# Mixture-of-experts feed forward: biases added in PSUM, the shared expert computed first, and GpSimd's preparations spread over three gaps between masks

## The chip, the cores and the metric

One NeuronCore of a Trainium2 chip runs the whole program in one launch. The metric is device time in microseconds (us). Engines are PE (TensorE, matrix products), ACT (ScalarE), DVE (VectorE), POOL (GpSimd) and SP (SyncE, which issues DMAs).

## The reference

`x` is 2048 tokens of 128 numbers. Eight residual layers are added to it in turn: causal attention with a latent and rotary parts (16 heads), a feed forward, a chunked linear memory, the same feed forward again, linear attention, and three more. Only the feed forward changes:

```python
x1 = x @ sw1.T + sb1;  x2 = x @ sw2.T + sb2                  # shared expert, 64 hidden
sh = ln(silu(x1) * x2, s_ln_g, s_ln_b)
shared_out = sh @ sw3.T + sb3
x_moe = x[index_b, index_t]                                  # 256 chosen tokens
expert_scores = sigmoid(x_moe @ eg_w.T + eg_b)               # 8 experts, best one taken
h1 = einsum('md,ehd->meh', x_moe, ew1) + eb1; h2 = einsum('md,ehd->meh', x_moe, ew2) + eb2
z = ln(silu(h1) * h2, sel_ln_g, sel_ln_b)
out_all = einsum('meh,edh->med', z, ew3) + eb3
final = shared_out.at[index].set(shared_out[index] * shared_w + expert_out * expert_w)
```

## The kernel before, in words

Each engine has its own instruction list, written out by hand; semaphores order them. Tokens lie on 128 partitions as 16 tiles, worked in G = 4 groups of four tiles. Between layers `ln_follow` adds a layer's output to `x` and normalises it on DVE (`stats` L140, `mv` L144, `xn` L150; POOL gives the root, L165 and L168), PE transposes `xn` (L194) and ACT copies that to `xnT` (L215).

**The attention.** `UNITS` are 160 units (g, qb, kt): head group g, block qb of 512 queries, tile kt of 128 keys, 4(qb+1) tiles to a block. For each unit PE makes scores (L633), ACT takes the exponential (L451), DVE clips it (L538), POOL masks it (L391) where kt >= 4 qb, and PE multiplies by the values two units later (L648), which waits for clip and mask. POOL so has work in the last four units of each block and nothing in the others. `prepare(n)`, called after a unit's masks, puts the feed forward's preparations into such gaps on POOL's list: after unit (1, 2, 11) `ffn_rows_gpsimd` and `ffn_tokens_gpsimd` (they wait for the 13 loads of `ffn_load` on SP), and in g = 3 `ffn_onehots_gpsimd` (L829 to L833), which builds the 0/1 matrices `f_gt` (gather) and `f_gm` (scatter).

**The feed forward**, run as layer 2 (rep 0) and layer 4 (rep 1). While `xn` arrives PE gathers the chosen tokens (L1050, into bank 4). Then:
- PE: shared hidden values (L1059, banks 0 to 3), gate (L1065, L1066), hidden values of all experts (L1071), 12 matmuls that only keep PE busy (L200).
- DVE adds the biases to each (L926, L994, L996), ACT takes Silu from the sum (L890, L898) and two small Exp between (L893, L895), DVE multiplies, takes moments (L934, L938, L1003, L1007), subtracts means (L1013, L1024) and scales (L1017, L1031).
- POOL takes the roots (L876 for the shared expert, L882 for the chosen tokens), each with an add before it and a product behind it.
- PE turns and multiplies the chosen tokens (L1086, L1096), then the shared ones (L1080), and puts three products per tile into one open sum: shared (L1107) and two scatters (L1108, L1109). DVE adds each group to `x` (L1035).
- Only in rep 0: POOL counts which tokens are chosen (`ffn_notin_gpsimd`, L843 to L848) once `f_onehot` and `dve_done` allow, PE folds a bias (L1045), DVE scales the third weights (L854) and counts repeats (L864, L865).

## Time and profile before

| | us |
|---|---|
| median of 3 runs (lowest, highest) | 1351.13 (1350.3, 1352.79) |
| the profiled execution | 1351.99 |
| its span, first to last instruction | 1350.3 |
| PE, DVE, ACT, POOL busy | 1249.2, 926.4, 719.2, 505.7 |

The mean granted TensorE clock was 0.958. A granted clock of 1.00 is 2.4 GHz, 0.50 is 1.2 GHz. Rows of the timeline give start, duration, engine, line, operation, `xN` merged instructions, and in brackets the idle time before and what ended it. An fp32 matmul shows as two records.

### The profile page before, as it was taken

Reading aid. Unit: us, or ns where it says so; the run is one execution under the profiler, and the core shown is the slowest. Engines: PE = TensorE matmul, PEld = TensorE weight load, DVE = VectorE, ACT = ScalarE, POOL = GpSimd, SP = SyncE. Lnnn points to the kernel's source line nnn. Section 1 sums busy time; section 2 is a strip of 40 time slices with the busy share of each in tenths; the row PEclk is TensorE's granted clock in tenths of the full one; section 3 lists DMA queues with packets and bytes.
Section 4 is the critical chain, followed back from the end, with each engine's and each line's share of the span. In section 5 each row is a group of like instructions: output and inputs, shape, how many; then the busy total and the mean of one; then the engine's idle time right before and its main releaser. Section 6 shows DMA issues by size and latency. Waiting matters only on the chain.

```text
span 1350.3 us, 22495 instructions
## 1 busy us (share of the span) xinstructions
PE 1249.2 (93%) x8522; PEld 882.6 (65%) x8522; DVE 926.4 (69%) x2148; ACT 719.2 (53%) x1085; POOL 505.7 (37%) x527
## 2 busy tenths in 40 slices
PE   7988989999787989899999999899997899999998
PEld 4222222222456857678888888778775899987886
DVE  6788767768685768865656666576665566667665
ACT  4888978969422226633333323355554443365554
POOL 5123252157343436422332223255554000055554
PEclk9899989979798989899999999999998999999999
DMA  3052815000010003100000000111100000103200
GB/s 75 24 79 63 125 47 72 0 2 1 3 38 1 1 1 134 36 1 1 1 1 2 2 2 2 64 63 64 63 1 1 1 0 1 64 12 116 71 9 16
DMA packets 18732, 42.54 MB, mean 32 GB/s; under 512 B 4352, under 2 KB 9696, under 8 KB 17120
## 3 DMA queue, kind: packets, MB, share of 16 engines
q1 hardware_dynamic: 17776, 40.90, 12.1%
q8 instruction: 67, 1.10, 0.3%
q10 hardware_dynamic: 848, 0.21, 0.1%
q14 instruction: 41, 0.34, 0.1%
HBM read 35.20 MB, written 5.90 MB: 30 GB/s over the span
## 4 chain that ended last, share of the span: by engine, by line
PE 68%; DVE 15%; ACT 6%; POOL 4%; issue 4%; SPq 2%; DMA 1%; POOLq 0%; ACTq 0%; DVEq 0%
PE pair L1848 12%; PE pair L2009 6%; PE pair L1646 4%; PE pair L648 4%; PE pair L2215 4%; ACT arena L451 4%; PE pair L1680 4%; PE pair L633 3%; PE pair L2188 3%; PE pair L1614 2%; PE pair L1722 2%; PE pair L1668 2%; PE pair L1705 2%; PE pair L1710 2%; PE pair L1686 2%
## 5 line engine op out<-in xcount | busy, mean ns | idle before, releaser
L451 ACT ACTIVATE arena<-pair 128x1024 f32<-128x1024 f32 (+3 forms) x320 | 260.0, 958 | 47.1 <-PE pair L633 46.5
L538 DVE TENSOR_SCALAR arena<-arena 128x1024 f32<-128x1024 f32 (+3 forms) x320 | 204.7, 659 | 69.2 <-ACT arena L451 66.6
L1848 PE MATMUL pair<-rounded 128*128 128x512 f32 x864 | 222.0, 393 | 0.0
L1919 POOL TENSOR_TENSOR arena<-arena 128x512 f32<-128x512 f32 x128 | 165.4, 1293 | 129.1 <-ACT arena L1858 128.2
L1848 PEld LDWEIGHTS pair<-rounded 128*128 128x128 f32 x864 | 161.4, 189 | 34.1 <-ACT arena L1858 0.4
L648 PE MATMUL pair<-arena 128*9 128x512 f32 (+3 forms) x1280 | 156.0, 562 | 11.1 <-POOL arena L391 10.5
L1875 DVE TENSOR_TENSOR pair<-pair,arena 128x512 f32<-128x512 f32 x144 | 100.3, 697 | 93.9 <-POOL arena L1919 89.6
L633 PEld LDWEIGHTS pair<-rounded 36*128 36x128 f32 x640 | 56.3, 196 | 147.3 <-ACT arena L451 102.0
L633 PE MATMUL pair<-rounded 36*128 36x512 f32 (+1 forms) x640 | 131.3, 471 | 15.5 <-DVE rounded L527 4.5
L1428 POOL TENSOR_TENSOR arena<-arena 128x512 f32<-128x512 f32 x64 | 80.2, 1284 | 158.3 <-ACT rounded L1464 150.2
L1858 ACT ACTIVATE arena<-pair 128x512 f32<-128x512 f32 x144 | 86.0, 597 | 95.5 <-PE pair L1848 94.9
L2009 PE MATMUL pair<-rounded 128*128 128x512 f32 x432 | 122.7, 393 | 10.8 <-DVE rounded L1880 10.8
L391 POOL TENSOR_SCALAR_AFFINE_SELECT arena<-arena 128x256 f32<-128x256 f32 x128 | 64.3, 529 | 174.6 <-DVE arena L538 174.5
L1865 ACT ACTIVATE rounded<-pair 128x512 fp32r<-128x512 f32 x144 | 86.2, 599 | 43.9 <-DVE pair L1875 35.8
L1463 ACT ACTIVATE arena<-pair 128x512 f32<-128x512 f32 x64 | 39.8, 622 | 125.5 <-PE pair L1646 125.5
L2009 PEld LDWEIGHTS pair<-rounded 128*128 128x128 f32 x432 | 80.1, 188 | 32.0 <-DVE rounded L1880 16.0
L1880 DVE TENSOR_TENSOR rounded<-pair,rounded 128x512 fp32r<-128x512 f32 x144 | 97.9, 680 | 0.2
L165 POOL TENSOR_SCALAR ve<-mv 128x4 f32<-128x4 f32 x32 | 7.5, 234 | 219.5 <-DVE mv L144 219.4
L2215 PE MATMUL pair<-arena 128*128 128x128 f32 x512 | 67.6, 279 | 1.0 <-DVE arena L2117 1.0
L1544 DVE TENSOR_TENSOR rounded<-pair,rounded 128x512 fp32r<-128x512 f32 x64 | 44.0, 690 | 33.8 <-ACT rounded L1464 33.7
L1646 PE MATMUL pair<-xnT,arena 128*128 128x128 f32 x512 | 62.5, 282 | 3.0 <-DVE arena L1514 3.0
L2215 PEld LDWEIGHTS pair<-arena 128*128 128x128 f32 x512 | 62.7, 191 | 3.4 <-DVE arena L2117 1.4
(335 smaller groups left out, 2208.2 us busy)
## 6 DMA issues: line engine op xcount, KB each, us to landing
arena<-combine SPq DMA_DIRECT2D x32, 512.0 KB, 6.0
rounded<-split_parts SPq DMA_DIRECT2D x36, 192.0 KB
arena<-in_G_w SPq DMA_DIRECT2D x3, 1152.0 KB, 10.4
split_parts<-rounded SPq DMA_DIRECT2D x8, 384.0 KB, 3.7
split_parts<-rounded SPq DMA_DIRECT2D x8, 192.0 KB, 2.2
x<-in_x SPq DMA_DIRECT2D x4, 256.0 KB, 4.3
arena<-in_C_wqkT SPq DMA_DIRECT2D x1, 1024.0 KB, 4.8
arena<-in_C_wnat SPq DMA_DIRECT2D x1, 1024.0 KB, 4.8
```

The costliest lines, as they stand in the source:

```text
L451: act.activation(pring[:, r % 6, :, c:NB], home[m][:, :, c:NB], ACT.Exp, scale=float(1.0 / np.sqrt(np.float32(DQK)))).then_inc(a_exp, 1)
L538: dve.tensor_scalar(pring[:, r, :, c:NB], pring[:, r, :, c:NB], 1.0 / top, top, ALU.max, ALU.min).then_inc(a_clip, 1)
L633: ins = pe.matmul(home[m][:, i, c:NB], stack[g % 2][1][rows, h, P * kt:P * (kt + 1)], stack[g % 2][0][rows, h, NB * qb + c:NB * (qb + 1)], ...
L648: ins = pe.matmul(bank[6 + j % 2][32 * head:32 * head + DH + 1, c:NB], vpad[:, kt, 4 * g + head, :], pring[:, r % 6, head % 2, c:NB], star ...
L1646: ins = pe.matmul(bank[i][:, P * j:P * (j + 1)], c_as[:, 4 * i + j, :], xnT[:, xtile(t)])
L1848: ins = pe.matmul(bank[mm % 2] if a == 0 else bank[2 + mm % 4], source[:, GI * e + P * i:GI * e + P * (i + 1)], xr[:, v, NB * b:NB * (b + ...
L1865: act.activation(g_hh[:, mm % 4, 0, :], bank[2 + mm % 4], ACT.Copy).then_inc(g_hi, 1)
L1875: dve.tensor_tensor(bank[2 + mm % 4], bank[2 + mm % 4], g_s[:, mm % 3, :], ALU.mult).then_inc(g_mul, 1)
L1880: dve.tensor_tensor(g_hh[:, mm % 4, 1, :], bank[2 + mm % 4], g_hh[:, mm % 4, 0, :].bitcast(F32), ALU.subtract).then_inc(g_lo, 1)
L1919: pool.tensor_tensor(g_s[:, mm % 3, :], g_s[:, mm % 3, :], weights_of(rep, b)[:, e - 1, :], ALU.mult).then_inc(g_sw, 1)
L2009: ins = pe.matmul(bank[6 + b % 2], source[:, GI * e + P * i:GI * e + P * (i + 1)], g_hh[:, mm % 4, v, :], start=(m == begins[b] and q == 0 ...
L2215: ins = pe.matmul(bank[6 + t % 2][:, 0:P], d_pT[:, i, P * q:P * (q + 1)], d_v[:, 4 * i + q, :], start=(i == 0 and q == 0), stop=(i == 3 an ...
```

## The change

Biases: the two hidden biases are split into bfloat16 parts, one part on row 0, the next on 64, a third on 96; a bfloat16 matmul with ones on those three rows (`f_rows`) opens each PSUM sum with the bias, and ACT and DVE then read PSUM itself. Means: the third weights are multiplied once by `f_mid` (identity minus 1/64), so no mean is subtracted later. Order: the shared expert is finished first and its sums left open; the scatters of the chosen tokens are added to them half by half. A first Silu of one column stands ahead of layers 2 and 4 on ACT. `ffn_prepare_vector` keeps only its last line, and `ffn_counts_vector` runs after the gate.

```diff
-            pool.wait_ge(dve_done, 1)
+            pool.wait_ge(ln_xn, 8)
...
+        def ffn_biases_gpsimd(pool):
...
+            for at in (64, 96):
+                c(pool.tensor_copy(f_bt[at:P], f_b12[at:P]))
+                c(pool.tensor_tensor(f_b12[at:P], f_b12[at:P], f_bt[at:P], ALU.subtract))
+        def ffn_weights_gpsimd(pool):
...
+            c(pool.tensor_copy(f_bt, f_b12))
+            c(pool.tensor_copy(f_bb, f_bt))
+            c(pool.memset(f_rows, 0.0))
+            for at in (0, 64, 96):
+                ins = pool.memset(f_rows[at:at + 1, :], 1.0)
+            c(ins)
+            c(pool.memset(f_mid, 0.0))
+            for i in range(2):
+                ins = pool.memset(f_mid[FH * i:FH * (i + 1), FH * i:FH * (i + 1)], -1.0 / FH)
+            c(ins)
+            c(pool.tensor_tensor(f_mid, f_mid, ident[:, :], ALU.add))
+            for kt in range(5):
+                ins = pool.tensor_scalar(f_w3[:, kt, :], f_w3raw[:, kt, :], f_gcol[:, kt:kt + 1], None, ALU.mult)
+            ins.then_inc(f_scaled, 1)
+            pool.wait_ge(f_scaled, 1)
         def ffn_prepare_vector(dve):
...
-            dve.wait_ge(f_onehot, 1)
...
+            dve.wait_ge(f_fold, 3)
...
+        def ffn_centred_scalar(act, part):
+            if part == 0:
+                act.wait_ge(f_fold, 1)
+                act.activation(f_w3[:, 0:4, :], bank[5][:, :].rearrange("p (k n) -> p k n", k=4), ACT.Copy
+                               ).then_inc(f_fold, 1)
+            else:
+                act.wait_ge(f_fold, 3)
+                act.activation(f_w3[0:FH, 4, :], bank[5][0:FH, 0:P], ACT.Copy).then_inc(f_fold, 1)
         def ffn_counts_vector(dve):
...
+            pool.tensor_tensor(f_rs, f_rv, mhalf[:, 0:T], ALU.pow).then_inc(f_rstd, 1)
...
+                pool.wait_ge(f_rstd, 3 * rep + 1 + m)
+                pool.tensor_tensor(f_rsm[:, m], f_rvm[:, m], mhalf[:, 0:NE + 1], ALU.pow).then_inc(f_rstd, 1)
         def ffn_scalar(act, rep):
...
             for g in range(G):
-                act.wait_ge(f_hsb, 4 * rep + g + 1)
...
+                act.wait_ge(f_hs, 4 * rep + g + 1)
+                act.activation(f_sg[:, 4 * g:4 * g + 4, :],
+                               bank[g][:, :].rearrange("p (t a h) -> p t a h", t=4, a=2)[:, :, 0, :], ACT.Silu
...
             act.wait_ge(f_lg, 2 * rep + 1)
+            for m in range(2):
+                act.wait_ge(f_hid, 4 * rep + 2 * m + 1)
+                act.activation(f_sm[:, m, NE], bank[5 - m][:, 256:256 + FH], ACT.Silu)
+                act.activation(f_sm[:, m, 0:NE], bank[2 * m][:, :].rearrange("p (e h) -> p e h", e=NE), ACT.Silu
+                               ).then_inc(f_silu, 1)
             act.activation(f_sc[:, 1], f_sc[:, 0], ACT.Exp, scale=-1.0).then_inc(f_ex, 1)
             act.wait_ge(f_lg, 2 * rep + 2)
             act.activation(f_sc[:, 12, :, 0:2], f_sc[:, 11, :, 0:2], ACT.Exp).then_inc(f_ex, 1)
...
+            for g in range(G):
...
+            for m in range(2):
+                act.wait_ge(f_zturn, 2 * rep + m + 1)
+                act.activation(f_zT[:, 0:4, P * m:P * (m + 1)],
+                               bank[4 + 2 * m][:, :].rearrange("p (k n) -> p k n", k=4), ACT.Copy)
+                act.activation(f_zT[0:FH + NE + 1, 4, P * m:P * (m + 1)], bank[5 + 2 * m][0:FH + NE + 1, 0:P], ACT.Copy
+                               ).then_inc(f_zc, 1)
+                act.wait_ge(f_mo, 2 * rep + m + 1)
+                act.activation(f_moe[:, m, :], bank[5 + 2 * m][:, P:2 * P], ACT.Copy).then_inc(f_moc, 1)
...
             for g in range(G):
-                dve.wait_ge(f_hs, 4 * rep + g + 1)
...
+                dve.wait_ge(f_silu, 6 * rep + g + 1)
+                dve.tensor_tensor(f_u[:, 4 * g:4 * g + 4, :], f_sg[:, 4 * g:4 * g + 4, :],
+                                  bank[g][:, :].rearrange("p (t a h) -> p t a h", t=4, a=2)[:, :, 1, :], ALU.mult
...
             def shared_sums(t0, t1):
...
+                    dve.bn_aggr(f_mv[:, t, :], f_st[:, t, :])
+            def moe_sums(n0, n1):
+                for n in range(n0, n1):
+                    dve.bn_stats(f_stm[:, n, :], f_um[:, n // (NE + 1), n % (NE + 1), :])
+            def moe_moments(n0, n1):
+                for n in range(n0, n1):
+                    dve.bn_aggr(f_mvm[:, n, :], f_stm[:, n, :])
+            def moe_times(m):
+                dve.wait_ge(f_hid, 4 * rep + 2 * m + 2)
+                dve.wait_ge(f_silu, 6 * rep + 4 + m + 1)
+                dve.tensor_tensor(f_um[:, m, NE], f_sm[:, m, NE], bank[5 - m][:, 256 + FH:256 + 2 * FH], ALU.mult)
+                dve.tensor_tensor(f_um[:, m, 0:NE], f_sm[:, m, 0:NE],
+                                  bank[2 * m + 1][:, :].rearrange("p (e h) -> p e h", e=NE), ALU.mult).then_inc(f_hmb, 1)
+                dve.wait_ge(f_hmb, 2 * rep + m + 1)
+            def moe_variances(m):
+                dve.tensor_scalar(f_rvm[:, m], f_mvm[:, (NE + 1) * m:(NE + 1) * (m + 1), 1], EPS, None,
+                                  ALU.add).then_inc(f_stat, 1)
+            def moe_scaled(m):
+                dve.wait_ge(f_rstd, 3 * rep + 2 + m)
+                c(dve.tensor_tensor(f_fac[:, m], f_rsm[:, m], sc[:, FAC, m], ALU.mult))
+                dve.tensor_tensor(f_z[:, m, 0:FH * (NE + 1)].rearrange("p (e h) -> p e h", h=FH), f_um[:, m],
+                                  f_fac[:, m].unsqueeze(2).broadcast_to([P, NE + 1, FH]), ALU.mult)
...
             def r(ins, work, t0, t1):
...
+            if rep == 0:
+                ffn_counts_vector(dve)
+            dve.wait_ge(f_hsb, 4 * rep + G)
+            shared_sums(0, T)
             dve.wait_ge(f_ex, 2 * rep + 1)
...
+            r(dve.reciprocal(sc[:, SIG], sc[:, 2]), shared_moments, 0, 4)
...
+              shared_moments, 12, T)
...
+            dve.tensor_scalar(f_rv, f_mv[:, :, 1], EPS, None, ALU.add).then_inc(f_stat, 1)
+            moe_times(0)
+            r(dve.tensor_reduce(sc[:, 8, :, 0], sc[:, 7, :, 0:NE], AX.X, ALU.max), moe_sums, 0, 3)
...
+            moe_variances(0)
...
+            c(dve.tensor_tensor(f_rsn, f_rs, f_notin, ALU.mult))
...
             for g in range(G):
...
+                dve.tensor_tensor(f_sh[:, ts, 0:FH], f_u[:, ts, :], f_rsn[:, ts].unsqueeze(2).broadcast_to([P, 4, FH]),
...
+            moe_times(1)
+            dve.wait_ge(f_ex, 2 * rep + 2)
...
+            moe_variances(1)
+            moe_scaled(0)
+            moe_scaled(1)
             for g in range(G):
...
         def ffn_gather(pe, rep, g):
             if rep == 0 and g == 0:
-                pe.wait_ge(f_w, 13 * 16)
+                pe.wait_ge(f_scaled, 1)
+                for kt in range(4):
+                    ins = pe.matmul(bank[5][:, P * kt:P * (kt + 1)], f_mid, f_w3[:, kt, :])
+                ins.then_inc(f_fold, 1)
+                pe.wait_ge(f_onehot, 1)
+            if rep == 0 and g == 1:
+                pe.wait_ge(f_fold, 2)
+                pe.matmul(bank[5][0:FH, 0:P], f_mid[0:FH, 0:FH], f_w3[0:FH, 4, :])
...
-                pe.wait_ge(f_onehot, 1)
...
             for g in range(G):
...
+                pe.matmul(bank[g][:, :], f_rows, f_bb[:, :, NE, :].unsqueeze(1).broadcast_to([P, 4, 2, FH]),
+                          start=True, stop=False)
...
+                    ins = pe.matmul(bank[g][:, P * i:P * (i + 1)], xnT[:, xtile(4 * g + i)], f_w12[:, :, NE, :],
+                                    start=False, stop=(i == 3))
...
-                pe.wait_ge(f_fold, 2)
+                pe.wait_ge(f_fold, 5)
...
+                pe.matmul(bank[5 - m][:, 256:384], f_rows, f_bb[:, :, NE, :], start=True, stop=False)
+                ins = pe.matmul(bank[5 - m][:, 256:384], f_xm[:, P * m:P * (m + 1)], f_w12[:, :, NE, :],
+                                start=False, stop=True)
...
+                    pe.matmul(bank[2 * m + a][:, :], f_rows, f_bb[:, a, 0:NE, :], start=True, stop=False)
+                    pe.matmul(bank[2 * m + a][:, :], f_xm[:, P * m:P * (m + 1)], f_w12[:, a, 0:NE, :],
+                              start=False, stop=True).then_inc(f_hid, 1)
+            fill(pe, 8, bank[6])
             def turn_shared(g):
...
+            def shared_out(g):
+                pe.wait_ge(f_sT, 4 * rep + g + 1)
+                pe.wait_ge(f_hmb, 2 * rep + g // 2 + 1)
+                for i in range(4):
+                    t = 4 * g + i
+                    pe.matmul(bank[g][:, P * i:P * (i + 1)], f_shT[0:FH + 1, P * t:P * (t + 1)], f_w3[0:FH + 1, 4, :],
+                              start=(i == 0), stop=False)
+            def turn_chosen(m):
...
+                    pe.transpose(bank[4 + 2 * m][:, P * kt:P * (kt + 1)], f_z[:, m, P * kt:P * (kt + 1)], ident[:, :])
+                pe.transpose(bank[5 + 2 * m][0:FH + NE + 1, 0:P], f_z[:, m, 4 * P:], ident[:, :]).then_inc(f_zturn, 1)
+            def chosen_out(m):
+                pe.wait_ge(f_zc, 2 * rep + m + 1)
+                for kt in range(5):
...
+                    ins = pe.matmul(bank[5 + 2 * m][:, P:2 * P], f_zT[0:rows, kt, P * m:P * (m + 1)],
+                                    f_w3[0:rows, kt, :], start=(kt == 0), stop=(kt == 4))
+                ins.then_inc(f_mo, 1)
+            def scatter(m, g):
+                pe.wait_ge(f_moc, 2 * rep + m + 1)
+                for i in range(4):
+                    t = 4 * g + i
+                    ins = pe.matmul(bank[g][:, P * i:P * (i + 1)], f_gm[:, m, P * t:P * (t + 1)], f_moe[:, m, :],
+                                    start=False, stop=(m == 1 and i == 3))
+                if m == 1:
+                    ins.then_inc(f_out, 1)
             turn_shared(0)
             turn_shared(1)
...
             turn_shared(2)
+            shared_out(0)
...
+            for g in range(1, G):
+                shared_out(g)
+            turn_chosen(0)
+            chosen_out(0)
+            scatter(0, 0)
+            turn_chosen(1)
+            scatter(0, 1)
+            chosen_out(1)
+            scatter(0, 2)
+            scatter(0, 3)
             for g in range(G):
...
+                scatter(1, g)
...
+        f_mid = arena.take(P)
+        f_rows = arena.take(P, dtype=BF16)
...
             def prepare(n):
...
-                if (g, qb, kt) == (1, 2, 11):
+                if (g, qb, kt) == (2, 1, 7):
                     ffn_rows_gpsimd(pool)
+                if (g, qb, kt) == (2, 2, 11):
+                    pool.wait_ge(a_mask, masks_to[n])
+                    ffn_biases_gpsimd(pool)
+                    ffn_weights_gpsimd(pool)
+                if (g, qb, kt) == (3, 1, 7):
                     ffn_tokens_gpsimd(pool)
...
-                if k + 1 not in (4, 5, 7):
+                if k + 1 in (1, 3):
+                    act.activation(first[:, :], mhalf[:, 0:1], ACT.Silu)
+                if k + 1 == 1:
+                    for g in range(G):
+                        ln_group_scalar(act, 1, g)
+                        if g in (0, 2):
+                            ffn_centred_scalar(act, g // 2)
+                elif k + 1 not in (4, 5, 7):
```

POOL's list in the attention, behind unit (1, 2, 11). L391 are masks, two to a masked unit. Before:

```order
L391 AFFINE_SELECT arena<-arena 128x2x128 x32
L807 IOTA arena 128x16
L808 CAST arena<-arena 128x16
L809 CAST arena<-arena 128x516
L811 TENSOR_SCALAR arena<-arena 128x258
L812 TENSOR_SCALAR arena<-arena 128x258
L813 TENSOR_TENSOR arena<-arena 128x258
L814 TENSOR_SCALAR arena<-arena 128x258
L815 TENSOR_TENSOR arena<-arena 128x258
L816 TENSOR_SCALAR arena<-arena 128x258
L817 TENSOR_TENSOR arena<-arena 128x258
L818 TENSOR_SCALAR arena<-arena 128x258
```

The tokens' three instructions follow (L822 to L824), then the masks of (1, 3, 12). After, these eleven stand between the masks of (2, 1, 7) and (2, 2, 8), the tokens' three behind (3, 1, 7) ahead of eight one-hots, and behind (2, 2, 11) stands a new block, whose last rows are five scalings of the third weights (L879):

```order
L391 AFFINE_SELECT arena<-arena 128x2x128 x8
L861 CAST arena<-arena 64x1152
L862 TENSOR_TENSOR arena<-arena 64x1152
L861 CAST arena<-arena 32x1152
L862 TENSOR_TENSOR arena<-arena 32x1152
L867 CAST arena<-arena 128x1152
L868 COPY arena<-arena 128x1152
L869 MEMSET arena 128x128
L871 MEMSET arena 1x128 x3
L873 MEMSET arena 128x128
L875 MEMSET arena 64x64 x2
L877 TENSOR_TENSOR arena<-arena,ident 128x128
```

So behind (1, 2, 11) POOL's list now goes from masks to masks.

ACT's list in a feed forward, from the copy of the gathered tokens. Before:

```order
L887 ACTIVATE arena<-pair 128x256
L890 ACT_TABLE_LOAD
L890 ACTIVATE arena<-arena 128x256 x4
L893 ACT_TABLE_LOAD
L893 ACTIVATE arena<-arena 128x18
L895 ACTIVATE arena<-arena 128x2x2
L898 ACT_TABLE_LOAD
L898 ACTIVATE arena<-arena 128x576 x2
```

After:

```order
L919 ACTIVATE arena<-pair 128x256
L922 ACTIVATE arena<-pair 128x256 x4
L928 ACTIVATE arena<-pair 128x64
L929 ACTIVATE arena<-pair 128x512
L928 ACTIVATE arena<-pair 128x64
L929 ACTIVATE arena<-pair 128x512
L931 ACT_TABLE_LOAD
L931 ACTIVATE arena<-arena 128x18
L933 ACTIVATE arena<-arena 128x2x2
```

One table load is left there, between the last Silu and the first Exp.

PE's list behind the hidden values of the experts. Before:

```order
L200 MATMUL pair<-ident 128x512 x12
L1086 MATMUL pair<-ident,arena 128x128 x4
L1088 MATMUL pair<-ident,arena 73x128
L1086 MATMUL pair<-ident,arena 128x128 x4
L1088 MATMUL pair<-ident,arena 73x128
L1080 MATMUL pair<-ident,arena 65x128 x8
L1096 MATMUL pair<-arena 128x128 x10
L1080 MATMUL pair<-ident,arena 65x128 x8
L1107 MATMUL pair<-arena 128x128
```

After:

```order
L200 MATMUL pair<-ident 128x512 x8
L1118 MATMUL pair<-ident,arena 65x128 x12
L1126 MATMUL pair<-arena 128x128 x4
L1118 MATMUL pair<-ident,arena 65x128 x4
L1126 MATMUL pair<-arena 128x128 x12
L1132 MATMUL pair<-ident,arena 128x128 x4
L1133 MATMUL pair<-ident,arena 73x128
L1139 MATMUL pair<-arena 128x128 x5
L1147 MATMUL pair<-arena,rounded 128x128 x4
```

Before, the chosen tokens' transposes and products came first and the 48 products into the open sums last; now the 16 shared products come before anything that waits for the chosen tokens.

## Rows read from the trace of the kernel before

**Rows 1.** Timeline of POOL from 155 to 320 us: start, us, instruction, idle before.

```profile
160.97 0.41 POOL L391 TENSOR_SCALAR_AFFINE_SELECT arena<-arena 128x256 f32<-128x256 f32 x1 [16.25 <-DVE arena L538]
...
179.30 0.15 POOL L807 IOTA arena<- 128x16 int32 x1 [13.43 <-DMA arena<-in_F_itc]
...
194.86 2.20 POOL L391 TENSOR_SCALAR_AFFINE_SELECT arena<-arena 128x256 f32<-128x256 f32 x6
...
202.59 0.41 POOL L391 TENSOR_SCALAR_AFFINE_SELECT arena<-arena 128x256 f32<-128x256 f32 x1 [2.61 <-DVE arena L538]
...
219.12 3.59 POOL L391 TENSOR_SCALAR_AFFINE_SELECT arena<-arena 128x256 f32<-128x256 f32 x6 [10.44 <-DVE arena L538]
...
240.05 0.41 POOL L391 TENSOR_SCALAR_AFFINE_SELECT arena<-arena 128x256 f32<-128x256 f32 x1 [16.24 <-DVE arena L538]
...
268.52 0.41 POOL L391 TENSOR_SCALAR_AFFINE_SELECT arena<-arena 128x256 f32<-128x256 f32 x1 [23.57 <-DVE arena L538]
...
275.00 0.41 POOL L391 TENSOR_SCALAR_AFFINE_SELECT arena<-arena 128x256 f32<-128x256 f32 x1 [1.58 <-DVE arena L538]
...
295.51 0.41 POOL L391 TENSOR_SCALAR_AFFINE_SELECT arena<-arena 128x256 f32<-128x256 f32 x1 [10.50 <-DVE arena L538]
...
300.39 12.77 POOL L829 TENSOR_SCALAR rounded<-arena 128x256 fp32r<-128x256 f32 x8
316.65 0.41 POOL L391 TENSOR_SCALAR_AFFINE_SELECT arena<-arena 128x256 f32<-128x256 f32 x1 [3.49 <-DVE arena L538]
```

**Rows 2.** Timeline of PE from 190 to 200 us.

```profile
195.77 1.89 PE L648 MATMUL pair<-arena 128*9 128x512 f32 x8 [5.00 <-POOL arena L391]
```

**Rows 3.** Timeline of POOL from 463 to 500 us.

```profile
480.99 2.93 POOL L876 TENSOR_TENSOR arena<-arena,mhalf 128x16 f32<-128x16 f32 x1
...
490.31 2.28 POOL L882 TENSOR_TENSOR arena<-arena,mhalf 128x9 f32<-128x9 f32 x1
```

**Rows 4.** Timeline of DVE from 403 to 505 us.

```profile
421.87 0.69 DVE L1035 TENSOR_TENSOR x<-pair,x 128x512 f32<-128x512 f32 x1 [7.34 <-PE pair L1109]
...
484.01 1.24 DVE L1003 BATCH_NORM_STATS2 arena<-arena 128x6 f32<-128x64 f32 x9
485.28 0.71 DVE L1007 BATCH_NORM_AGGREGATE arena<-arena 128x2 f32<-128x6 f32 x9
...
503.91 0.69 DVE L1035 TENSOR_TENSOR x<-pair,x 128x512 f32<-128x512 f32 x1 [7.24 <-PE pair L1109]
```

**Rows 5.** Chain of waits from 370 to 383 us: start, us, what.

```profile
372.82 4.42 issue
377.25 4.72 DVE xn L150 x3
```

**Rows 6.** Timeline of POOL from 370 to 386 us.

```profile
372.71 4.53 POOL L843 TENSOR_TENSOR arena<-rounded 128x2048 f32<-128x2048 f32 x1
```

**Rows 7.** Timeline of PE from 376 to 490 us.

```profile
382.01 0.85 PE L194 MATMUL pair<-ident,xn 128*128 128x128 f32 x4 [3.42 <-DVE xn L150]
382.65 3.42 PE L1050 MATMUL pair<-rounded,xn 128*128 128x256 f32 x8
...
469.64 3.73 PE L1059 MATMUL pair<-arena,xnT 128*128 128x128 f32 x32
...
477.54 10.46 PE L200 MATMUL pair<-ident 128*128 128x512 f32 x24
```

**Rows 8.** Busy time in a stretch: us, each engine's busy time, granted clock, DMA.

```profile
277.00:293.00 16.00, 16.00 (x78) 4.74 (x70) 8.91 (x21) 8.86 (x12) 6.47 (x10) 0.50 0.01 2
```

**Rows 9.** Timeline of DVE from 178 to 196 us.

```profile
183.19 0.69 DVE L538 TENSOR_SCALAR arena<-arena 128x1024 f32<-128x1024 f32 x1 [0.22 <-ACT arena L451]
```

**Rows 10.** Timeline of ACT from 463 to 500 us.

```profile
474.57 1.28 ACT L893 ACT_TABLE_LOAD   x1
...
481.95 0.68 ACT L898 ACTIVATE arena<-arena 128x576 f32<-128x576 f32 x1 [1.87 <-DVE arena L996]
```

**Rows 11.** Chain of waits from 500 to 516 us.

```profile
511.92 0.45 PE pair L194 x4
```

157 lines of the change are left out of this document (33 added, 124 removed).

## The prediction

> **What bounds the kernel now.** I read the windows and the chain of waits first, to see which engine ends each stretch, then the timeline of the engine that the chain names. In the attention ACT sets the pace, and POOL matters only when its masks are late. That happens once: POOL comes to the rows' work after unit (1, 2, 11), waits 13.43 us for the last index load, until 179.30, and reaches the masks of (1, 3, 12) at 194.86 [rows 1]; PE stands 5.00 us for them [rows 2]. One head group later the same masks follow an idle time of 23.57 us on POOL [rows 1]. In the feed forwards DVE is the spine, with roots on POOL in it (2.93 us for 16 columns, 2.28 for 9 [rows 3]), and the end is a PE stretch of 48 products, for which DVE stands 7.34 and 7.24 us [rows 4]. At the start of the first feed forward something else is in the chain: the last normalisation, four `xn` instructions, costs 4.42 + 4.72 us [rows 5] while POOL counts the chosen tokens, with a first instruction of 4.53 us [rows 6]. PE idles 3.42 us for it and then takes 3.42 us for its gather [rows 7].
>
> **Attention.** From the first mask of (1, 2, 8) to that of (2, 1, 4) the kernel takes 219.12 - 160.97 = 58.15 us; the same stretch one group on takes 295.51 - 240.05 = 55.46 [rows 1]. The second has no late mask, yet PE ran at 1.2 GHz from 277 to 293 (granted 0.50, PE busy all 16 us [rows 8]). So removing the stall is worth 2.7 us if the clock falls at the change of head group as it did there, and up to (202.59 - 160.97) - (275.00 - 240.05) = 6.7 us if what follows keeps the pace that followed the stall. The two changes of head group are then alike (no rotary or compact work in either), so I take the near row: **2.7**, ends 0 and 6.7.
>
> What must fit into the gaps: the rows' and the tokens' fourteen instructions took 194.86 - 179.30 = 15.6 us together; the gap behind (2, 1, 7) has 16.24 us of idle POOL before 240.05, and only the rows' eleven go there [rows 1]. The tokens' three (15.6 x 3/14 = 3.3 us) go ahead of the eight one-hots of 12.77 us, behind which POOL still idles 3.49 us [rows 1]. The new block after (2, 2, 11) has 23.57 us. Its price isn't in the trace; its bounds: six passes over 1152 elements, at the pace of the 2048-element add 4.53 x 1152/2048 = 2.5 us each [rows 6], are 15 us if copies cost as much as adds, 10 at half; the five scalings of 128 elements lie between half and all of a one-hot of 256 (12.77/8 = 1.6 us [rows 1]), 4 to 8 us; eight short instructions 1 to 3 us. That is 15 to 26 us; I take 19. Cover is 4.6 us, and beyond it each microsecond is one of late masks. While POOL works for 2.5 us at a time a clip on DVE can come late; PE takes the values two units behind the scores, so I cost that at 0, at worst 1.
>
> The one-hots took 1.6 us each beside clips that leave DVE 0.22 us of 0.91 [rows 1, 9], and the next mask followed on an idle POOL. The `xn` rows look different: four cost 9.1 us beside one POOL add and its successors [rows 5, 6]. The Trainium skill (SBUF — State Buffer, Who interferes with whom) says that a DVE instruction in a two-port mode and a GpSimd instruction exclude each other for their whole length; by it the second pair of rows is what one expects and the first is not, and what it would do to the new block is the second rival.
>
> **First feed forward, entry.** With the count waiting for `ln_xn` 8 the four `xn` take about 1.0 us and PE becomes the late one: it was free at 382.01 - 3.42 = 378.59 [rows 7]. It has five fp32 matmuls of 128 columns more (the centring): 3.73/32 = 0.117 us a record [rows 7], at most, at full clock, twice that at half, so 1.1 to 2.3 us; I take 1.6. Transposes start at 380.2 instead of 382.01, gain 1.8. With no idle time and no low clock the gather of the last group should take half of its 3.42 and the transposes 0.2 less; that is 1.7 to 1.9. Together **3.5** (2 to 5).
>
> **Both feed forwards, from the shared hidden values (H) to the first add to `x`.** Before, in rep 1: 469.64 to 503.91, 34.3 us [rows 4, 7]. In rep 0 the repeat counts, 1.6 us of DVE, stand in it too, 35.9. After:
> - PE: 16 matmuls 3.7, four bias openings of 512 bfloat16 columns (an estimate: a quarter of an fp32 matmul, two records of 10.46/24 = 0.44 us [rows 7], 0.22) 0.9, gate 1.0, three hidden products with their openings 3 x 1.1, and 0.2 to land: H + 9.1.
> - ACT: Silu over 64 and 512 columns 0.9 (0.68 for 576 [rows 10] and a second start), table load 1.28 [rows 10], Exp 0.2: H + 11.5 = E. The load now stands behind both Silus and DVE idles some 3 us for it; in rep 0 that idle time hides the counts.
> - DVE from E: 16 aggregates at 0.71/9 = 0.08 [rows 4] and seven small ones, 2.2; a product out of PSUM 0.9; nine sums 1.24, nine aggregates 0.71 [rows 4], small ones 0.7; scaled `f_sh` 1.6: E + 7.3. POOL's root of 2.93 us [rows 3] lies beside the middle of this. The second half costs 0.9 + 1.24 + 0.71 + 0.7, then the first `f_z` 1.1: E + 12. An add, a product and their links leave POOL's part; the last root (2.28 [rows 3]) ends at E + 13.1, beside that `f_z`.
> - PE meanwhile makes the shared products. Then per half five transposes 0.75, copies 0.9, five products 1.3, a copy 0.3; with scatters in the gaps the first sum closes 9.8 us after the first `f_z`.
>
> Total 11.5 + 12 + 9.8 = 33.3 us. Rep 1 gains 1.0, rep 0 **2.6**. The likely error of this sum is 2 us either way in each.
>
> **Behind the first add.** Sums then close 0.9 us apart (eight records of 0.112) instead of 2.7 (24), and DVE, with 2.0 us for the first group and 2.9 for the others, is the late one: rep 0 gains the 0.7 that DVE idled, **0.7**. In rep 1 PE's transposes for the linear attention began at 511.92, behind its last product [rows 11], so PE set the start. Now they wait for `xn`: first add at 469.64 + 33.3 = 502.9, two groups' adds and moments and one normalisation 5.0, 507.9. Gain **4.0**, the 1.0 contained in it.
>
> **Sum.** 2.7 + 3.5 + 2.6 + 0.7 + 4.0 = 13.5 us. Against the profiled execution's 1351.99 that is 1338.5; the median is 0.86 lower, so **1338**. A measurement of this kernel tells 0.2%, 2.7 us, from no change.
>
> **Rivals.**
> 1. *Better on every count*: 6.7 in the attention, 5 at the entry, 2 more in each feed forward: 1351.1 - 23 = 1328. For: the low clock at the change of head group came without a long stall. Against: a sum forgets small handoffs.
> 2. *POOL's new block is late (slower).* Place: masks of (2, 3, 12). If clips and POOL excluded each other wholly, POOL would have 0.22 us of 0.91 [rows 9], and 14 us of work would take 58; the masks would be 34 late, 1338 + 34 = 1372. It makes the kernel slower from 23.6 + 13.5 = 37 us of block on. Against it stand the one-hots [rows 1]. By the skill's rule this is the time.
> 3. *PE's tail at 1.2 GHz.* PE waits in small gaps for `f_sh` and copies; 16 transposes and 16 products, 5 us, take 10 and each feed forward gives back 3; with nothing from the attention: 1351.1 - 13.5 + 6 + 2.7 = 1346.
> 4. *It doesn't do what it says*: the late Exp, with DVE idle ahead of it, and clips behind POOL's adds give back all, 1350.
>
> **Chances.** Forecast (1333 to 1342) 0.59; rival 1 0.12; rival 3 (1342 to 1349) 0.20; rival 4 0.05; rival 2 0.04. The range 1331 to 1347 leaves out rivals 2 and 4, the end of 3 and half of 1. Faster by over 0.2% 0.91 (forecast, 1, 3), within 0.05 (4), slower 0.04 (2).
>
> **What would show it.** Masks of (1, 3, 12) behind an idle POOL, no PE wait of microseconds there, and the granted clock at the next head group. POOL's block, from the first cast of the biases to the last scaling, below 23.6 us. The last four `xn` of the first feed forward in 1 us, the count behind them. One table load per feed forward, between Silu and Exp, with DVE idle ahead of it. The first transposes of the linear attention waiting for `xn`. What would make it wrong: a mask late in head group 2, PE at 1.2 GHz while the shared sums are made, or a first add to `x` later than H + 35.

## The result and the profile after

| | before | after |
|---|---|---|
| median of the runs compared (lowest, highest), us | 1351.33 (1346.48, 1355.99) | 1346.32 (1339.07, 1351.56) |
| ratio to before, 95% interval | | 0.9962 (0.9945 to 0.9978) |
| the profiled execution, its span, us | 1351.99, 1350.3 | 1346.62, 1344.8 |
| mean granted clock | 0.958 | 0.957 |

Faster by 5.0 us (3.0 to 7.4 by the interval), where 13.1 were forecast for the median. 1346.32 lies inside the range of 1331 to 1347, at its edge, and outside the forecast's own 1333 to 1342.

I cut both profiled executions at the same events and compare the pieces:

| from, to | before | after | change |
|---|---|---|---|
| start to first mask of (1,2,8) | 160.97 | 163.91 | +2.94 |
| (1,2,8) to (2,1,4) | 58.15 | 51.30 | -6.85 |
| (2,1,4) to (2,2,8) | 20.93 | 21.00 | +0.07 |
| (2,2,8) to (2,3,12): the new block | 28.47 | 34.81 | +6.34 |
| (2,3,12) to (3,1,4): change of head group | 26.99 | 22.82 | -4.17 |
| (3,1,4) to (3,2,8): tokens, one-hots | 21.14 | 22.74 | +1.60 |
| (3,2,8) to (3,3,12) | 28.48 | 32.36 | +3.88 |
| (3,3,12) to the first output product of the attention, L692 | 11.21 | 11.21 | 0 |
| L692 to the first add to `x`, rep 0 | 65.53 | 58.06 | -7.47 |
| that add to the shared hidden values of rep 1 | 47.77 | 47.27 | -0.50 |
| those to the first add, rep 1 | 34.27 | 32.90 | -1.37 |
| that add to the first 512-column product of layer 5 | 11.05 | 9.59 | -1.46 |
| that product to the end | 835.34 | 836.83 | +1.49 |

The feed forwards gave 7.47 + 0.50 + 1.37 + 1.46 = 10.8 us, as much as the prediction's 13.5 - 2.7. The attention gave nothing: L692 begins 3.81 us later, where 2.7 earlier were forecast. The first row, 2.94 of these 3.81, has nothing of the change in it: the granted clock was 0.91 from 80 to 100 and from 120 to 140 us, and 1.00 before. The last 1.49 is the final store: at the last transposes the gain still stood at 7.3 us (1346.16 before, 1338.87 after), of which 5.5 are left at the end of the span.

Two places in the attention are new. First GpSimd's timeline of the changed kernel behind the masks of (2,2,11); columns as in [rows 1]:

```profile
241.19 1.14 POOL L861 CAST arena<-arena 64x1152 bf16<-64x1152 f32 x1
242.41 2.69 POOL L862 TENSOR_TENSOR arena<-arena 64x1152 f32<-64x1152 f32 x1
245.17 1.49 POOL L861 CAST arena<-arena 32x1152 bf16<-32x1152 f32 x1
246.74 2.70 POOL L862 TENSOR_TENSOR arena<-arena 32x1152 f32<-32x1152 f32 x1
...
257.15 5.75 POOL L879 TENSOR_SCALAR arena<-arena 128x128 f32<-128x128 f32 x5
...
271.02 0.41 POOL L391 TENSOR_SCALAR_AFFINE_SELECT arena<-arena 128x256 f32<-128x256 f32 x1 [8.13 <-DVE arena L538]
```

The block takes 241.19 to 262.90, 21.7 us, and 8.13 us of idle time follow: it is in time. Beside it, clips one by one on DVE, the waits of PE, and windows (busy time of PE, PEld, DVE, ACT and POOL, then the granted clock):

```profile
242.84 2.81 DVE L538 TENSOR_SCALAR arena<-arena 128x1024 f32<-128x1024 f32 x1
245.58 1.63 DVE L538 TENSOR_SCALAR arena<-arena 128x1024 f32<-128x1024 f32 x1
247.13 2.86 DVE L538 TENSOR_SCALAR arena<-arena 128x1024 f32<-128x1024 f32 x1
...
245.80 1.90 PE L648 MATMUL pair<-arena 128*9 128x512 f32 x8 [1.52 <-DVE arena L538]
250.05 1.89 PE L648 MATMUL pair<-arena 128*9 128x512 f32 x8 [1.20 <-DVE arena L538]
...
244.00:247.00 3.00, 1.48 (x10) 0.16 (x8) 3.00 (x2) 2.47 (x3) 2.85 (x3) 0.72 0.02 5
247.00:250.00 3.00, 1.85 (x8) 0.50 (x4) 3.00 (x3) 1.53 (x2) 2.94 (x2) 0.50 0.00 0
250.00:253.00 3.00, 2.95 (x14) 0.93 (x14) 3.00 (x3) 0.41 (x1) 2.88 (x3) 0.50 0.00 0
```

A clip takes 0.69 us elsewhere [rows 9]. The one that starts at 242.84, behind the start of the first subtraction, ends at 245.65, 0.55 us after it; the one at 247.13 ends at 249.99, 0.55 after the second. PE stands 2.7 us for them, and its clock is at 1.2 GHz until about 256. Of the 6.34 us lost, 2.7 are the stall; the rest I put down to that clock.

The second place is the tokens, ahead of the one-hots. GpSimd, and PE behind it:

```profile
298.49 0.98 POOL L829 IOTA arena<- 128x1024 int32 x1
299.54 1.40 POOL L830 CAST arena<-arena 128x1024 f32<-128x1024 int32 x1
301.03 1.09 POOL L831 TENSOR_SCALAR arena<-arena 128x2 f32<-128x2 f32 x1
302.22 14.40 POOL L836 TENSOR_SCALAR rounded<-arena 128x256 fp32r<-128x256 f32 x8
316.58 2.88 POOL L391 TENSOR_SCALAR_AFFINE_SELECT arena<-arena 128x256 f32<-128x256 f32 x6
...
317.99 1.90 PE L648 MATMUL pair<-arena 128*9 128x512 f32 x8 [1.90 <-POOL arena L391]
...
320.00:324.00 4.00, 4.00 (x24) 1.07 (x24) 0.59 (x2) 1.72 (x4) 2.68 (x5) 0.50 0.00 0
324.00:328.00 4.00, 4.00 (x28) 1.26 (x24) 3.38 (x5) 3.82 (x6) 4.00 (x4) 0.50 0.00 0
```

There is no idle time ahead of the masks at 316.58, where GpSimd idled 3.49 us before [rows 1]. PE waits 1.90 us for them, and then runs at 1.2 GHz with no idle time.

The feed forward's own rows: the last `xn` of the entry, the last transposes (at 382.01 before [rows 7]) and the first shared hidden product of rep 0, and rep 1 with its first add ([rows 4] has it at 503.91) and the first products of layer 5.

```profile
376.59 1.11 DVE L150 TENSOR_SCALAR xn<-x,mv,rstd 128x128 f32<-128x128 f32 x4 [0.47 <-POOL rstd L168]
383.15 0.60 PE L194 MATMUL pair<-ident,xn 128*128 128x128 f32 x4
...
385.31 0.38 PE L1090 MATMUL pair<-arena 128*128 128x512 bf16 x1
...
465.48 0.38 PE L1090 MATMUL pair<-arena 128*128 128x512 bf16 x1
498.38 0.69 DVE L1061 TENSOR_TENSOR x<-pair,x 128x512 f32<-128x512 f32 x1 [8.65 <-PE pair L1147]
503.34 0.66 PE L194 MATMUL pair<-ident,xn 128*128 128x128 f32 x4 [2.32 <-DVE xn L150]
507.20 1.12 PE L194 MATMUL pair<-ident,xn 128*128 128x128 f32 x4 [3.21 <-DVE xn L150]
507.97 4.69 PE L1672 MATMUL pair<-rounded 128*128 128x512 f32 x12
```

The same shared hidden product in the kernel before:

```profile
385.91 3.73 PE L1059 MATMUL pair<-arena,xnT 128*128 128x128 f32 x32
```

### The profile page after: what moved, and what is told of

It reads as the page before. It is cut to its first block, busy times and chain, and to the rows that moved or that the text cites. A ratio compares the mean times of both kernels' runs of the same rounds, so it can differ in the third digit from the quotient of the medians.

```text
span 1344.8 us, 22525 instructions
## 1 busy us (share of the span) xinstructions
PE 1246.7 (93%) x8534; PEld 880.3 (65%) x8536; DVE 910.7 (68%) x2127; ACT 716.1 (53%) x1089; POOL 523.0 (39%) x534
## 3 DMA queue, kind: packets, MB, share of 16 engines
q8 instruction: 68, 1.11, 0.4%
## 4 chain that ended last, share of the span: by engine, by line
PE 70%; DVE 13%; ACT 8%; issue 4%; POOL 4%; POOLq 0%; ACTq 0%; DVEq 0%
PE pair L1906 12%; PE pair L2067 6%; ACT arena L451 5%; PE pair L648 5%; PE pair L1704 4%; PE pair L2273 4%; PE pair L633 4%; PE pair L1738 4%; PE pair L2246 3%; PE pair L1672 2%; PE pair L1780 2%; PE pair L1726 2%; PE pair L1763 2%; PE pair L1768 2%; PE pair L1744 2%
## 5 line engine op out<-in xcount | busy, mean ns | idle before, releaser
L538 DVE TENSOR_SCALAR arena<-arena 128x1024 f32<-128x1024 f32 (+3 forms) x320 | 211.9, 683 | 65.5 <-ACT arena L451 62.9
L648 PE MATMUL pair<-arena 128*9 128x512 f32 (+3 forms) x1280 | 158.4, 570 | 11.4 <-POOL arena L391 8.3
L391 POOL TENSOR_SCALAR_AFFINE_SELECT arena<-arena 128x256 f32<-128x256 f32 x128 | 65.8, 541 | 166.3 <-DVE arena L538 166.3
L648 PEld LDWEIGHTS pair<-arena 128*9 128x9 f32 x1280 | 19.6, 89 | 70.0 <-DVE arena L538 38.4
## 6 DMA issues: line engine op xcount, KB each, us to landing
arena<-in_G_w SPq DMA_DIRECT2D x3, 1152.0 KB, 11.4
```

The source lines that it names most:

```text
L538: dve.tensor_scalar(pring[:, r, :, c:NB], pring[:, r, :, c:NB], 1.0 / top, top, ALU.max, ALU.min).then_inc(a_clip, 1)
L648: ins = pe.matmul(bank[6 + j % 2][32 * head:32 * head + DH + 1, c:NB], vpad[:, kt, 4 * g + head, :], pring[:, r % 6, head % 2, c:NB], star ...
```

## The experiments

My theory was that both new places in the attention cost what the table shows, the tokens through late masks and the block through held clips. The rival was that the clock falls somewhere in each execution, and that these two profiles only caught it at other places. What all kernels measured stands in one table: the ratio to the kernel before, and from each one's profiled execution the lengths of stretches, named by their ends' masks. The profiled execution is one of many and not always near the median (k5's, 1343.25 us, is its slowest, k4's, 1338.3, among its fastest), so a stretch shows a mechanism and the ratio shows what it is worth. At full clock and with no wait the four stretches of the attention are 28.5, 21.2, 20.9 and 28.5 us.

| kernel | ratio, interval (median, runs) | (2,2,8)-(2,3,12) | to (3,1,4) | to (3,2,8) | to (3,3,12) | L692 to add |
|---|---|---|---|---|---|---|
| before | 1 | 28.47 | 26.99 | 21.14 | 28.48 | 65.53 |
| after | 0.9962, 0.9945-0.9978 (1346.3, 20) | 34.81 | 22.82 | 22.74 | 32.36 | 58.06 |
| k1 | 0.9974, 0.9950-0.9997 (1348.6, 12) | 31.28 | 21.22 | 22.74 | 30.21 | 63.97 |
| k7 | 0.9943, 0.9919-0.9967 (1343.0, 12) | 28.55 | 22.74 | 20.93 | 28.47 | 63.43 |
| k2 | 0.9910, 0.9882-0.9937 (1340.0, 10) | 28.66 | 26.99 | 22.95 | 32.79 | 53.46 |
| k3 | 0.9888, 0.9852-0.9925 (1334.9, 5) | 36.04 | 21.25 | 20.93 | 28.48 | 53.46 |
| k3 again | 0.9899, 0.9858-0.9940 (1335.7, 6) | 34.76 | 22.82 | 20.92 | 28.49 | 53.46 |
| k4 | 0.9939, 0.9915-0.9964 (1344.3, 12) | 37.28 | 21.24 | 22.74 | 28.05 | 58.42 |
| k8 | 0.9945, 0.9923-0.9966 (1344.6, 12) | 34.34 | 21.26 | 22.73 | 31.24 | 58.07 |
| k5 | 0.9893, 0.9859-0.9927 (1336.3, 6) | 30.65 | 25.32 | 22.44 | 28.48 | 56.12 |
| k9 | 0.9926, 0.9898-0.9955 (1341.6, 6) | 36.64 | 24.15 | 20.93 | 28.49 | 53.47 |
| k11 | 0.9881, 0.9856-0.9907 (1335.4, 6) | 34.85 | 22.80 | 20.94 | 28.48 | 53.47 |
| k6 | 0.9947, 0.9924-0.9971 (1343.2, 12) | 35.05 | 22.82 | 20.93 | 28.47 | 60.50 |
| k10, one execution | (1341.6; before, median 1352.5) | 30.35 | 20.95 | 20.93 | 28.48 | 63.58 |
| k12, one execution | (1356.5; before, 1353.5) | 43.32 | 21.25 | 20.93 | 28.48 | 63.94 |

### Where the tokens stand: k1, k7, k3

k1 is the kernel before with two calls moved; k7 differs in the tokens' place.

```diff
-                if (g, qb, kt) == (1, 2, 11):
+                if (g, qb, kt) == (2, 1, 7):
                     ffn_rows_gpsimd(pool)
+                if (g, qb, kt) == (3, 1, 7):    # k7: (2, 2, 11)
                     ffn_tokens_gpsimd(pool)
```

> The kernel before with one edit: GpSimd's rows are prepared behind the masks of unit (2,1,7) and its tokens ahead of the one-hots of (3,1,7), as in the changed kernel; no feed-forward edit and no new block. Theory A (the stall at 195 us is removed in full, and the tokens make the masks of (3,2,8) late): the stretch from the first mask of (1,2,8) to that of (2,1,4) falls from 58.2 us to about 51.5; the masks of (3,2,8) come directly behind the one-hots with no idle time, and the stretch behind them to the first mask of (3,3,12) takes 30 to 33 us instead of 28.5; in all 1 to 5 us less than the kernel before. Rival B (the tokens are covered, as the prediction had it): the same first stretch, the last one stays at 28.5 us, in all 6 to 7 us less. Rival C (the stall's time comes back as clock): nothing gained, within 1 us of before.

> The kernel before with the rows behind (2,1,7) and the tokens behind (2,2,11); against k1 only the tokens' place differs. Theory A (tokens ahead of the one-hots make the masks of (3,2,8) late): those masks have 3 us or more of idle GpSimd ahead of them, the two stretches from (3,1,4) to (3,3,12) take 49.4 to 49.8 us together instead of k1's 52.95; in all 2 to 5 us less than k1. Rival B (k1's 3.5 us there were chance): within 1 us of k1.

k1's masks of (3,2,8) follow the one-hots directly, with 22.74 and 30.21 us, 52.95 together, in the last two stretches; k7 has 3.49 us of idle GpSimd ahead of them and 49.40. The stall at 195 us is gone in both: 28.48 us from the first mask of (1,2,8) to that of (1,3,12), where before had 33.89. k7 gains 7.7 us (4.5 to 11), k1 3.5 (0.4 to 6.8). The medians are 5.6 us apart; the ratios, 4.2, with intervals that overlap. Theory A holds in both by the masks, and by the totals as far as these tell.

k3 is the changed kernel with the tokens behind the weights' block instead.

```diff
                     ffn_weights_gpsimd(pool)
-                if (g, qb, kt) == (3, 1, 7):
                     ffn_tokens_gpsimd(pool)
```

> The changed kernel with the tokens (an iota, a cast and a small one, 3.5 us) directly behind the weights' block of (2,2,11), where GpSimd was idle for 8.1 us before its next mask, instead of ahead of the one-hots of (3,1,7). Theory A (the late masks of (3,2,8) lower the clock behind them): the stretch (3,2,8) to (3,3,12) falls from 32.4 us to about 28.5 and the one ahead of it from 22.7 to about 21.2; in all 3 to 5.5 us less than the changed kernel, 8 to 10.5 less than before. Rival B (the clock falls there whatever GpSimd does): the masks are in time but the time stays at that of the changed kernel within 1 us.

> The same kernel as k3_tokens_early, since that one had only five runs. Theory A (early tokens keep the clock up behind them, in most executions): 1335 to 1341 us, 4 us or more below the changed kernel's 1346.3. Rival B (the 1334.9 was the good end of the usual scatter of executions): 1342 to 1346.

The two series agree: 14 to 15 us below the kernel before, 9 to 10 below the changed one, and neither interval touches its. That is more than the 5.5 of late masks. GpSimd's timeline of the second series has the cover back:

```profile
297.81 12.77 POOL L836 TENSOR_SCALAR rounded<-arena 128x256 fp32r<-128x256 f32 x8
314.07 0.41 POOL L391 TENSOR_SCALAR_AFFINE_SELECT arena<-arena 128x256 f32<-128x256 f32 x1 [3.49 <-DVE arena L538]
```

The eight one-hots take 12.77 us here and 14.40 behind the tokens, in k1 too, so 3.7 us of tokens put in front took 5.4 us of the gap. The rest of the gain is at the end of the attention: L692 to the first add is 4.6 us shorter. The 12 us from the start of L692, of the changed kernel and of k3 again:

```profile
360.15:372.15 12.00, 9.94 (x41) 8.74 (x42) 7.48 (x34) 2.98 (x4) 3.04 (x6) 0.50 0.00 1
```

```profile
353.76:365.76 12.00, 9.94 (x63) 8.89 (x64) 8.96 (x40) 4.47 (x7) 3.82 (x6) 0.86 0.00 1
```

PE is busy as long in both, at a granted clock of 0.50 and 0.86. Whether the late masks bring the lower clock there isn't shown: k2 has the late masks and 53.46 too, k4 and k8 have them and 58, and k5, with the tokens early, has 56.12.

### The block beside the clips: k2, k4, k8

k2 leaves the split out, k4 and k8 put another instruction in place of its subtraction.

```diff
-                    ffn_biases_gpsimd(pool)        # k2
...
-                c(pool.tensor_tensor(f_b12[at:P], f_b12[at:P], f_bt[at:P], ALU.subtract))
+                c(pool.tensor_scalar(f_b12[at:P], f_b12[at:P], 1.0, None, ALU.mult))    # k4
+                c(pool.tensor_scalar(f_b12[at:P], f_b12[at:P], f_gcol[at:P, 0:1], None, ALU.mult))    # k8
```

> The changed kernel without the four instructions that split the biases (two casts and two subtractions on partitions 64 to 127, 8 us of GpSimd's time): the low parts of the biases are then wrong in the output. Theory A (the subtractions hold VectorE's clips, TensorE waits for them and its clock falls): the stretch from the first mask of (2,2,8) to that of (2,3,12) falls from 34.8 us to 28.5 to 30, no clip there takes over 2 us, the granted clock stays at 1.00 between 241 and 256 us; in all 5 to 6.5 us less than the changed kernel, 10 to 11.5 less than before. Rival B (the 6.3 us are where the clock happened to fall in that one execution): the stretch loses its long clips but the time against before stays at -5, within 1.5.

> The changed kernel with each of the two subtractions of the split (two tensors read, 1152 elements a partition) put as a multiplication by 1.0 of the same tile, which reads one tensor: the low parts of the biases are then wrong in the output. Theory A1 (a GpSimd instruction that reads two tensors keeps VectorE's clips from starting until it ends; one that reads one does not): the clips beside it take about 0.7 us as elsewhere, the stretch (2,2,8) to (2,3,12) falls from 34.8 to 29 to 31 us, in all 4 to 6 us less than the changed kernel. Rival A2 (any long GpSimd instruction does, by its length; the casts beside it held clips for 1.6 us too): clips last as long as the multiplication, 1.5 to 2.7 us, and the stretch stays over 33 us; in all within 2 us of the changed kernel.

> As k4_one_input, but the factor of the multiplication is a column of a tile instead of a constant (the low parts of the biases are wrong in the output). In the trace so far GpSimd's one-hots and scalings, which take their scalar from a column, leave the clips at 0.67 to 0.83 us, while casts, subtractions and k4's multiplication by a constant held them to their own end. Theory C (the form with a column operand doesn't hold VectorE): clips beside it take 0.7 to 1.1 us, the stretch (2,2,8) to (2,3,12) is 29 to 32 us instead of k4's 37.3. Rival A2 (any long GpSimd instruction does): clips of 2 to 3.6 us beside it, the stretch 34 to 38 us. In total C gives 0 to 4 us less than k4.

k2 clears the stretch: 28.66 us. It gains 7.0 us on the changed kernel (2.6 to 11.4), of the size that theory A gave. But the low clock that the block had is there in the next stretch, 26.99 us, as in the kernel before. This window of k2 answers to [rows 8]:

```profile
270.00:288.00 18.00, 17.50 (x88) 5.34 (x88) 10.11 (x26) 10.18 (x14) 7.13 (x11) 0.53 0.01 2
```

From (2,2,8) to (3,1,4) the kernels without the split differ among themselves: before takes 55.46 us and k2 55.65, with the low clock at the change of head group, and k7 51.29, without it. Those with the full split on GpSimd, in one piece, take 57.29 to 57.87. k1 has nothing of GpSimd's in that gap and still 31.28 us in the first of the two stretches: the granted clock was 0.50 from 245 to 250 us. So the rival has a share too. The block costs 2 us against the first two and 6 against k7, and k2's 7.0 us are not read from these stretches. k2 meets theory A in the stretch and in the total; that the one makes the other isn't shown.

k4 and k8 refute the theories that two inputs, or the constant, do it. GpSimd and the clip beside it, k4, then k8 with both of its multiplications:

```profile
236.69 3.45 POOL L862 TENSOR_SCALAR arena<-arena 64x1152 f32<-64x1152 f32 x1
...
237.12 3.58 DVE L538 TENSOR_SCALAR arena<-arena 128x1024 f32<-128x1024 f32 x1
```

```profile
240.75 3.52 POOL L862 TENSOR_SCALAR arena<-arena 64x1152 f32<-64x1152 f32 x1
...
241.18 3.65 DVE L538 TENSOR_SCALAR arena<-arena 128x1024 f32<-128x1024 f32 x1
...
245.92 4.04 POOL L862 TENSOR_SCALAR arena<-arena 32x1152 f32<-32x1152 f32 x1
...
246.29 0.68 DVE L538 TENSOR_SCALAR arena<-arena 128x1024 f32<-128x1024 f32 x1
247.49 3.01 DVE L538 TENSOR_SCALAR arena<-arena 128x1024 f32<-128x1024 f32 x1
```

The second multiplication of k8 lets one clip pass in 0.68 us and holds the next one 3.01 us. The totals don't follow the waits: in k4 PE stands 2.28 + 1.94 = 4.2 us for clips, in the changed kernel 2.7, and k4's median is 2.0 us lower, k8's 1.7, within the intervals.

### Ways round it: k5, k9

k5 is k3's kernel with the split on VectorE, one instruction behind the clips of each of six units of (2,3). k9 is k3's with casts and subtractions in four pieces.

```diff
+                    if h == 1 and UNITS[n] in BSPLIT:    # (2, 3, kt), kt = 0, 2, 4, 5, 6, 7
+                        ffn_split_vector(dve, BSPLIT.index(UNITS[n]))
...
+                for n in range(0, 1152, 288):    # k9
+                    c(pool.tensor_copy(bt[at:P, n:n + 288], b12[at:P, n:n + 288]))
+                    c(pool.tensor_tensor(b12[at:P, n:n + 288], b12[at:P, n:n + 288], bt[at:P, n:n + 288],
+                                         ALU.subtract))
```

> As k3_tokens_early, but the six casts, subtractions and copies of the biases are on VectorE, one behind the clips of each of six units of block (2,3), and GpSimd keeps only the weights and the tokens. Theory A (GpSimd's casts and subtractions cost by holding the clips): each of the six takes 0.4 to 1.4 us on VectorE, no clip takes over 1.5 us beside GpSimd's rest, the stretch (2,2,8) to (2,3,12) is 28.5 to 31 us where k3 had 36.0; in all 3 to 7 us less than k3's kernel. Rival B (the low clock is only moved: where the stretch is clean, the granted clock falls at the next change of head group instead, as in the kernel before and in k2, whose next stretch took 27.0 us against 21.2): the stretch is clean but the next one takes 27 us, in all within 2 us of k3's kernel.

> k3's kernel with each cast and each subtraction of the biases in four pieces of 288 columns. Theory A (a clip is held until the GpSimd instruction beside it ends): no clip beside the pieces takes over 1.5 us, where k3 has 2.86; DVE gets its turn between pieces, TensorE waits under 1 us in all there and the stretch (2,2,8) to (2,3,12) falls from 34.8 - 36.0 us to 29 - 32. Whether the sum falls is another matter: by k5, which cleared the same stretch and gained nothing, the low clock then comes in a later stretch, and the total stays within 2 us of k3's kernel.

k5 went as rival B had it: the stretch is 30.65 us instead of 34.8 to 36.0, the next is 25.32 (in its slowest execution), and the total is k3's, 1336.3 against 1334.9 and 1335.7. The subtraction of 64 x 1152 takes 1.41 us on VectorE against 2.69. The six are 5.5 us of new work for VectorE, so k5 prices moving the split, not leaving it out. Theory A of k9 fell for a reason that I had not weighed: no clip took over 1.63 us, but the pieces cost GpSimd more, block and tokens ran from 240.20 to 271.78, and PE waited for the masks, 6.43 us. In all k9 takes 4 to 5 us more than k3's two series by the ratios, with intervals that overlap, where within 2 was expected.

```profile
272.77 1.89 PE L648 MATMUL pair<-arena 128*9 128x512 f32 x8 [6.43 <-POOL arena L391]
```

### The entry and the early Silu: k6, k11

```diff
-            pool.wait_ge(ln_xn, 8)    # k6, from k3's kernel
...
-                if k + 1 in (1, 3):       # k11, from k3's kernel
-                    act.activation(first[:, :], mhalf[:, 0:1], ACT.Silu)
```

> k3's kernel without the count's wait for ln_xn 8: GpSimd counts the chosen tokens as soon as its last root of layer 1 is out, beside VectorE's last xn. Theory A (the first add of the count, 2048 elements and 4.5 us long, holds the xn, and that was the entry's loss in the kernel before): the last four xn of the first feed forward take 5 to 9 us instead of about 1, and from TensorE's first output product of the attention (L692) to the first add to x of the first feed forward it is 57 to 61 us instead of k3's 53.46; in all 3.5 to 7 us more than k3's kernel. Rival B (the count is done before the xn come, or they pass beside it): the same as k3's kernel within 1 us.

> k3's kernel without the one-column Silu ahead of layers 2 and 4. Theory A (it loads ACT's table in a gap, so the load falls off the path of the shared hidden values): without it the Silu of the first group waits 1.28 us for its table in each feed forward, but DVE has all four groups to multiply before the gate's branch ends, so from the first shared hidden product (L1090) to the first add to x it is 0.5 to 1.3 us longer than k3's 32.9 in the second feed forward; in all 1 to 2.6 us more than k3's kernel. Rival B (the load hides behind PE's products anyway): the same within 0.3 us in that stretch.

k6 shows the entry's mechanism; DVE and GpSimd in it:

```profile
373.11 9.17 DVE L150 TENSOR_SCALAR xn<-x,mv,rstd 128x128 f32<-128x128 f32 x4 [0.47 <-POOL rstd L168]
```

```profile
373.05 4.52 POOL L849 TENSOR_TENSOR arena<-rounded 128x2048 f32<-128x2048 f32 x1
377.64 6.18 POOL L852 TENSOR_TENSOR arena<-arena 128x1024 f32<-128x1024 f32 x7
```

From L692 to the first add k6 takes 60.50 us instead of 53.46, and in all some 7 us more than k3's kernel. With the wait the same four `xn` take 1.11 us (the changed kernel). One semaphore wait is worth 7 us there. In k11 rival B holds: the table load of 1.28 us comes back at 455.46, and from the first add of rep 0 to that of rep 1 it is 80.21 us against 80.15. The early Silu does nothing that shows.

### What holds a clip: k10, k12

Both put a chain of GpSimd instructions on scratch words behind the masks of (2,2,11), with k7's placing of rows and tokens. k12's words reach 128 columns into `attn`, so part of the attention's output is overwritten in it.

> One look at what holds VectorE's clips. As k7_rows_tokens_apart, with a chain of GpSimd instructions on scratch words behind the masks of (2,2,11), ahead of the tokens; nothing of the feed forward changes: a memset of 1024 columns, a multiplication by a constant in place on 128 partitions and again on partitions 64 to 127, an is_equal with a column operand on 128 partitions in place, an addition of two halves of 512 columns, four multiplications of 256 columns. Theory D (length alone decides): every one of them over 1.3 us holds the clip beside it to its own end, 2 us and more for the three of 1024 columns. Theory E (the one-hots are spared by their operation, is_equal): the multiplications hold, the is_equal leaves clips at 0.7 to 1.1 us. Theory F (partitions decide: the subtractions of the split stand on 64 and 32, one-hots and scalings on 128): only the one on 64 partitions holds clips over 2 us.

> One look. As k10_probe, with other instructions in the chain on scratch words, nothing of the feed forward changed: a memset of 1152 columns, a multiplication by a constant of 1152 columns and one of 1024, a product of two tensors (the same words twice) of 1152 and one of 1024, and a multiplication of 1152 columns on partitions 64 to 127. Theory G (columns beyond 1024 decide): a clip beside each of 1152 columns lasts 2.5 us or more, beside each of 1024 at most 1.5. Theory H (the words decide: the biases stand elsewhere than the scratch words): no clip over 1.6 us beside any of them. Theory I (two reading streams decide for the products): both products hold, 2 us or more, whatever their length.

k10, GpSimd and then two clips beside its first multiplication:

```profile
242.02 3.38 POOL L2304 TENSOR_SCALAR arena<-arena 128x1024 f32<-128x1024 f32 x1
...
242.66 1.26 DVE L538 TENSOR_SCALAR arena<-arena 128x1024 f32<-128x1024 f32 x1 [0.18 <-ACT arena L451]
244.49 1.46 DVE L538 TENSOR_SCALAR arena<-arena 128x1024 f32<-128x1024 f32 x1
```

k12, GpSimd's chain, the clips beside it, and PE's two longest waits:

```profile
243.59 3.44 POOL L2305 TENSOR_SCALAR arena<-arena 128x1152 f32<-128x1152 f32 x1
247.12 3.39 POOL L2306 TENSOR_SCALAR arena<-arena 128x1024 f32<-128x1024 f32 x1
250.59 2.42 POOL L2307 TENSOR_TENSOR arena<-arena 128x1152 f32<-128x1152 f32 x1
253.09 2.22 POOL L2308 TENSOR_TENSOR arena<-arena 128x1024 f32<-128x1024 f32 x1
...
244.12 3.46 DVE L538 TENSOR_SCALAR arena<-arena 128x1024 f32<-128x1024 f32 x1
247.50 1.51 DVE L538 TENSOR_SCALAR arena<-arena 128x1024 f32<-128x1024 f32 x1
250.97 2.58 DVE L538 TENSOR_SCALAR arena<-arena 128x1024 f32<-128x1024 f32 x1
253.48 2.38 DVE L538 TENSOR_SCALAR arena<-arena 128x1024 f32<-128x1024 f32 x1
...
247.73 1.90 PE L648 MATMUL pair<-arena 128*9 128x512 f32 x8 [2.17 <-DVE arena L538]
259.45 1.04 PE L648 MATMUL pair<-arena 128*9 128x512 f32 x8 [3.42 <-DVE arena L538]
```

Multiplications by a constant hold a clip to their end at 1152 columns (3.46 us) and leave it at 1.52 or less at 1024, here and in k10, in the same words: theory G. Products of two tensors hold it at both lengths (2.58, 2.38): theory I. Theories D, E, F and H fall. Only these two lengths were tried, in one execution each, and k8's clip of 0.68 us beside 1152 columns doesn't fit G, so the length alone doesn't settle it. k12 is also a larger dose of what the changed kernel's block does: 6.4 us of waits of PE for clips, then a granted clock of 0.50 for most of 260 to 278 and a stretch of 43.32 us, 14.8 over k7's, with the masks long ready. The whole, 1356.5 us, is 13.5 above k7's median, but it is one execution, and the one of the kernel before beside it took 1353.5. The stretch shows what held clips cost PE, its clock included; that the split's milder ones cost the total is shown only where the tokens stand late (k2 against the changed kernel), and with the tokens early it isn't (k5 against k3).

## Why the prediction was wrong, step by step

- *Feed forward, 10.8 us*: the sum held in these two profiles, 10.8 measured. By term: the entry, 3.5, became (385.91 - 356.34) - (385.31 - 360.15) = 4.4 us (L692 to the first shared hidden product); from there to the first add, 2.6 became 7.47 - 4.4 = 3.1; spacing 0.7 became 0.50; rep 1's own 1.0 became 1.37. That the sum met is partly luck. Both profiles have PE at 1.2 GHz in the 12 us from L692. Where it isn't (granted 0.85 to 0.86 in k7, k3 and k6), L692 to the first shared hidden product takes 27.5 us in k7 and 27.6 in k6, against 20.6 in k3: the entry is worth 7 us there, twice the term. Behind rep 1's first add 3.0 became 1.46: PE's first transposes did come 5.0 us after that add, as worked out, but they don't set the start of layer 5's products. The next group's `xn` does, with PE idle for it at 507.20, and this I had not followed.
- *The stall, 2.7 (ends 0, 6.7)*: 6.85 us in the profile, and k7, which has nothing else, gains 7.7 (4.5 to 11). The near row that I took, a low clock at the change of head group, comes in some executions only: from (1,3,12) to (2,1,4) k5, k6, k7 and k12 took 26.8 us, k1 and k8 23.9, the changed kernel and k3 22.7 to 22.8, k4 21.2. The totals are nearer to the far end.
- *Cover of the tokens*: the step that failed first. I set 3.3 us of tokens against 3.49 of idle time, a margin of 0.2, and added the one-hots at their old 12.77 us. They took 14.40, the tokens 3.7; the masks came late and the clock fell behind them, 1.60 + 3.88 = 5.5 us by the stretches, 4.2 by the ratios of k1 and k7. I gave this no price and no rival.
- *The block's length, 19 (15 to 26)*: 21.7, with 8.13 us to spare. Right.
- *Clips behind the block's adds, 0, at worst 1*: the other step that failed. PE waits two units behind the scores, but two clips of 2.8 us in a row use that up. 2.7 us of waits and a low clock made 6.34. The next stretch came out 4.17 shorter than before's, so the two cost 2.2 together; but k7 has that shorter stretch as well, behind a block that holds nothing. What this is worth in the total is open: 7.0 us by k2, which leaves the split out, nothing by k5, which moves it to VectorE.
- *Rival 2* had the mechanism and not the place: clips and GpSimd do exclude each other there, but it is DVE and PE that lose, not GpSimd, whose block was in time. I had put this at 0.04 because of the one-hots. They hold nothing: the clips beside the changed kernel's one-hots take 0.67 to 0.83 us. The Trainium skill (SBUF — State Buffer, Who interferes with whom) says that VectorE in a mode of two ports and GpSimd share one pair of ports, and that whoever issues first has it for the whole instruction. The subtractions, the count's add (k6: 9.17 us for four `xn`) and k12's 1152 columns agree with it; the one-hots, the multiplications of 1024 columns and k8's clip of 0.68 us do not, and there the measurement decides.
- *Rival 3* gave the right time, 1346, for a wrong reason: PE's tail in the feed forward is as fast as forecast.

So 13.5 us was nearly what k3's kernel gives (1335 us, 14 to 15 below before), though not by the forecast's terms: the stall and the entry gave more, the block took some of it back. The changed kernel gives 9 to 10 us less than k3's, for three instructions of 3.7 us at the wrong place. The late masks account for 5.5 of these by the stretches; 4.6 are the clock at the end of the attention, which isn't tied to them.

k3's kernel beats both, 1334.9 and 1335.7 in two series. k5 and k11 are no faster within the intervals.

## What to carry to other kernels

Work put into an idle gap on an off-path engine needs a margin, and the instructions already there have to be taken at the pace they have behind the new ones; price both sides of the gap, the mask that becomes late and the engine whose instructions the new ones hold (here VectorE's clips). A wait of PE of 2 us costs more than itself when PE's clock falls behind it, so look at the stretches behind a wait too. And compare stretches over a change, not totals alone, in more than one execution: a low clock that one edit removes can stand in the next stretch.

## What the hardware showed

- Executions of one kernel differ by where the clock falls. Over 27 executions of the kernel before, spans went from 1340.3 us at a mean granted clock of 0.967 to 1356.7 at 0.953.
- GpSimd and a VectorE clip of 128x1024: the longest clip was 1.63 us beside casts of 1152 columns, 2.87 beside subtractions of 1152, 3.65 beside multiplications of 1152 (k8; its second one let a clip of 0.68 pass), 1.52 beside multiplications of 1024 (k10, k12) and 0.88 beside one-hots of 256 (k3). Alone it takes 0.69. What in the instruction decides is open.
- One-hots of GpSimd beside clips took 12.77 us directly behind the masks of the block before (k3 again) and 14.40 behind the tokens (the changed kernel).
- Cutting a GpSimd cast and subtraction of 1152 columns into four pieces raised the pair from 4.0 and 4.3 us (64 and 32 partitions, from first start to the next pair's) to 7.3 and 8.0 us (k9), beside clips.
